# Attention score matmuls over 128 rows instead of 48 and 49, with zero rows under the stacked pieces

**Profile.** One profiled execution on the slowest core, in us unless ns is written; L12 is line 12 of the kernel. 1 busy time (PEld: TensorE's weight loads), 2 busy tenths in 40 slices (PEclk: granted clock), 3 DMA queues, 4 the chain that ended last, 5 costly groups with the idle time before them and its releaser, 6 DMA issues.

```text
span 1186.5 us, 22125 instructions
## 1 busy us (share of the span) xinstructions
PE 902.2 (76%) x5996; PEld 497.6 (42%) x6014; DVE 906.4 (76%) x4050; ACT 717.4 (60%) x1008; POOL 653.6 (55%) x371
## 2 busy tenths in 40 slices
PE   3893959687887968788796868778796878876564
PEld 2541424444443434444353434444444444434333
DVE  1316099897879788787969879786978978798997
ACT  1342576675757576575757567566756757586652
POOL 2101077582928467392837649283755829285942
PEclk9565679888888787888888788878878888889767
DMA  6211103020111102011110202011020201100000
GB/s 143 38 15 31 15 8 38 1 41 8 34 14 28 20 7 41 1 34 14 34 14 8 41 0 35 14 34 14 14 35 0 40 9 31 16 10 1 6 1 9
DMA packets 51538, 26.51 MB, mean 22 GB/s; under 512 B 5168, under 2 KB 51120, under 8 KB 51312
## 3 DMA queue, kind: packets, MB, share of 16 engines
q1 hardware_dynamic: 51504, 26.11, 13.3%
HBM read 19.93 MB, written 5.24 MB: 21 GB/s over the span
## 4 chain that ended last, share of the span: by engine, by line
PE 45%; DVE 32%; ACT 10%; issue 9%; DMA 1%; SPq 1%; POOL 1%; DVEq 1%; ACTq 0%; POOLq 0%
DVE prob L906 12%; PE misc L1123 6%; PE score L1103 6%; PE score L1073 5%; DVE late_scores L773 5%; ACT prob L636 4%; PE score L1076 4%; PE score L1105 3%; PE score L1184 3%; PE score L1196 3%; PE misc L1212 3%; PE score L1153 2%; PE misc L1125 2%; DVE cand_left L870 2%; ACT pieces_t L598 2%
## 5 line engine op out<-in xcount | busy, mean ns | idle before, releaser
L445 POOL TENSOR_TENSOR acc<-acc,prob 128x1024 f32<-128x1024 f32 x186 | 440.2, 2367 | 16.6 <-DVE prob L906 0.5
L906 DVE SCALAR_TENSOR_TENSOR prob<-score,cut,prob 128x1024 f32<-128x1024 f32 x256 | 316.7, 1278 | 33.6 <-ACT prob L636 32.4
L636 ACT ACTIVATE prob<-score,neg_lse,unit 128x1024 f32<-128x1024 f32 x256 | 299.4, 1201 | 62.6 <-PE score L1184 43.7
L1184 PE MATMUL score<-sel,pieces_t 128*128 128x512 f16 x512 | 172.5, 437 | 106.8 <-DVE prob L906 102.1
L557 ACT ACTIVATE probs<-score 128x512 f32<-128x512 f32 x192 | 112.4, 599 | 124.4 <-PE score L1105 122.3
L418 POOL TENSOR_TENSOR scale<-bounded,half_neg 128x2 f32<-128x2 f32 x16 | 11.2, 701 | 315.5 <-DVE bounded L817 315.5
L540 ACT ACTIVATE late_scores<-score 128x512 bf16<-128x512 f32 x128 | 73.7, 597 | 97.7 <-PE score L1076 97.7
L1103 PE MATMUL score<-q_stack,k_stack 49*128 49x512 bf16 x192 | 90.0, 468 | 47.5 <-DVE prob L906 23.2
L1184 PEld LDWEIGHTS score<-sel,pieces_t 128*128 128x128 f16 x512 | 44.1, 109 | 191.7 <-DVE prob L906 154.2
L788 DVE RECIPROCAL y_t<-misc 128x256 f32<-128x256 f32 x16 | 28.1, 1756 | 107.5 <-PE misc L1125 107.5
L1073 PE MATMUL score<-k_ahead,q_ahead 48*128 48x256 bf16 (+1 forms) x512 | 89.8, 287 | 26.4 <-ACT probs L557 12.7
(11 more groups left out here) (115 smaller groups left out, 1618.0 us busy)
## 6 DMA issues: line engine op xcount, KB each, us to landing
q_ahead<-q_scratch SPq DMA_DIRECT2D x96, 64.0 KB
q_stack<-q_scratch SPq DMA_DIRECT2D x96, 64.0 KB
q_scratch<-qk_piece SPq DMA_DIRECT2D x16, 192.0 KB, 2.4
xin<-x SPq DMA_DIRECT2D x16, 128.0 KB, 4.5
xres<-x SPq DMA_DIRECT2D x16, 128.0 KB, 4.9
out<-fin SPq DMA_DIRECT2D x16, 128.0 KB, 5.4
k_ahead<-qk_piece SPq DMA_DIRECT2D x96, 4.0 KB
k_stack<-qk_piece SPq DMA_DIRECT2D x96, 4.0 KB
```

Of the source, the lines that this page charges most:

```text
L445: eng.tensor_tensor(acc[:, j, :], so_far, prob[:, j * FH + h, :], ALU.add).then_inc(acc_added, 1)
L636: eng.activation(prob[:, g, :], score[g % BUFS][:, :], ACT.Exp, bias=neg_lse[:, j, h:h + 1], scale=unit[:, :]).then_inc(prob_made, 1)
L906: eng.scalar_tensor_tensor(prob[:, g, :], score[g % BUFS][:, :], cut[:, j, h:h + 1], prob[:, g, :], ALU.is_ge, ALU.mult).then_inc(prob_mas ...
L1184: ins = eng.matmul(score[g % BUFS][:, cols], pieces_t[:, j, h, :], sel[:, cols], start=True, stop=True)
```

**Timings so far.**

- median of 3 runs: 1193.2 us (1185.57 to 1194.11)
- profiled execution: 1188.38 us, span 1186.5 us
- TensorE matmuls busy: 902.2 us (76%)
- VectorE busy: 906.4 us (76%)
- ScalarE busy: 717.4 us (60%)
- GpSimd busy: 653.6 us (55%)
- mean granted TensorE clock: 0.803 of full speed
- chain that ended last: TensorE 45%, VectorE 32%, ScalarE 10%, issue 9%

**Computes.**

```python
def layernorm(x): return (x - mean(x)) / sqrt(var(x) + 1e-5)

x = L0_attn_x                                    # (16, 256, 128)
# attention: 16 query heads of width 8, one key head and one value head
qkv = layernorm(x) @ w_attn                      # (16, 256, 144)
q, k, v = qkv[..., :128], qkv[..., 128:136], qkv[..., 136:]
att = softmax(where(causal, einsum('bhqd,bkd->bhqk', q, k) / sqrt(8), -inf))
x = x + einsum('bhqk,bkd->bhqd', att, v) @ w_proj
# expert layer on the normalised x
xn = rmsnorm(layernorm(x), gamma)
sim = einsum('pbnhd,hkpd->pbnhk', xn @ wq.T, keys)   # 2 x 8 lists of 32 key scores
sx, ix = top_k(sim[0], 16); sy, iy = top_k(sim[1], 16)
scores, pk = top_k(sx[..., :, None] + sy[..., None, :], 16)    # 16 best pairs a head
indices = (ix * 32 + iy of each pair)[pk]
h = gelu(einsum('bnd,bnhkd->bnhk', xn, table_down[indices])) * softmax(scores)
out = x + einsum('bnhk,bnhkd->bnd', h, table_up[indices])
```

**Change tried.** The four stacks grow to 128 partitions. VectorE clears them once, before the first layer norm, and the DMAs that first fill `k_ahead`, `q_ahead`, `k_stack` and `q_stack` wait for that. The matmuls take `[:, ...]` of the stacks as before, so they now contract over 128 rows, of which 48 or 49 hold data and the others zero. Matmuls, their columns and all transfers stay the same in number.

```diff
--- before.py
+++ after.py
@@ -100,10 +100,10 @@
         qk_rest = sb("qk_rest", [P, 2 * T])
         v_next = sb("v_next", [P, TILES, HD])
 
-        q_stack = sb("q_stack", [STACK + 1, H, T], BF16)
-        k_stack = sb("k_stack", [STACK + 1, T], BF16)
-        q_ahead = sb("q_ahead", [STACK, H, T], BF16)
-        k_ahead = sb("k_ahead", [STACK, T], BF16)
+        q_stack = sb("q_stack", [P, H, T], BF16)
+        k_stack = sb("k_stack", [P, T], BF16)
+        q_ahead = sb("q_ahead", [P, H, T], BF16)
+        k_ahead = sb("k_ahead", [P, T], BF16)
 
 
         v_blocks = sb("v_blocks", [P, TILES, 4 * (32 + HD)])
@@ -168,6 +168,7 @@
 
         weights_in = signal("weights_in")
         wa_in = signal("wa_in")
+        stack_cleared = signal("stack_cleared")
         ident_in = signal("ident_in")
         consts_in = signal("consts_in")
         ones_in = signal("ones_in")
@@ -300,6 +301,8 @@
                 stored = held(eng, every(scratch_in, b))
                 if later(b):
                     eng.wait_ge(max_scores, used)
+                else:
+                    eng.wait_ge(stack_cleared, 4)
                 for c in range(len(K_PIECE)):
                     eng.dma_start(k_ahead[c * HD:(c + 1) * HD, :],
                                   qk_piece[D - 2 * HD:D - HD, K_PIECE[c], T:2 * T]).then_inc(ahead_in, 16)
@@ -942,6 +946,10 @@
                                   misc[1][:, 0:TILES * D], ALU.add).then_inc(fin_made, 1)
 
             def prologue():
+                for stack in (k_ahead, k_stack):
+                    eng.memset(stack[:, :], 0.0).then_inc(stack_cleared, 1)
+                for stack in (q_ahead, q_stack):
+                    eng.memset(stack[:, :, :].rearrange("p h t -> p (h t)"), 0.0).then_inc(stack_cleared, 1)
                 ln1(0)
                 eng.wait_ge(consts_in, 16)
                 eng.tensor_copy(cb[:, :], consts_f[:, 0:SEL]).then_inc(setup_dve, 1)
```

**Predicted.** TensorE was taken to bound the kernel, with gain only through its clock: 5.6 us over 14 iterations is 78 us, prologue 5 to 8, against clears up to 7; three quarters counted, 58 us, so 1135 us, range 1098 to 1176.

**After the run.** The edit saved 9.9% of the run time.

The changed kernel takes 1074.46 us (median of 4 runs, 1074.33 to 1074.99) against 1193.33 us before (4 runs, 1185.57 to 1194.11): a ratio of 0.9006, 95% interval 0.896 to 0.9051.

The account below looks back on a forecast made before the run.

Parts of the forecast that it names:

- Idle rows are part of the reason for the low clock, and zero rows count as work: In the 48- and 49-row score passes, idle rows help hold the clock at 0.50; zero rows should count as work.
- Three quarters of the sum: Discount to 58 us, because TensorE's idle spell before the fall at 522 us may still drop the clock for microseconds.
- the sum of 78 us for the loop: Loop gain before the discount: 5.6 us an iteration over 14 iterations.
- 0.75 to 0.82 us for a unit (scores, mask, two fillers) at the high level: First pass in the 520 us iteration: a unit falls from 1.30 us to this; 4 units give 2.0 us.
- The other stages in the sum of 5.6 us an iteration: Beside the 4 units: eight transposes give 0.8 us, six units of the maximum pass 1.4, weighing 1.4.
- The prologue gives 5 to 8 us, against clears of up to 7 us: Prologue gains 5 to 8 us; VectorE's clears before the first layer norm cost up to 7, partly hidden.
- VectorE allows the gain: In the loop, VectorE permits the 5.6 us an iteration, since its 1.8 us wait for the transposes goes too.
- The way to the other side: Clock follows idle spells alone, zero rows change nothing, clears delay the start by 7 us: 1200 us; slower given 0.03.

**Why the prediction was right in direction and half in size.**

The main cause of the 119 us: with 128 rows in the scores TensorE keeps its 2.4 GHz level through both score passes, the transposes and the weighing, where it ran at 1.2 GHz for some 13 us in each iteration of 68.25 us; an iteration now takes 60.26. A variant with 64 rows showed the price of the clock in one run, with the same instructions: an iteration took 74.72 us with the granted clock at 0.50 for 26 us of these stages and 61.83 us with it at 1.00 throughout them.

- **Idle rows are part of the reason for the low clock, and zero rows count as work: right.** Before, windows with TensorE busy for 2.00 of 2 us in 49-row scores stood at 0.50; after, windows as busy as these stand at 1.00. With scores, masks and fillers all cut to 49 rows the clock stayed low for 24 us on end, without an exposed weight load, and the kernel took 1239.2 us, against 1201.0 us for the kernel before; with the score stacks padded to 96 rows it took 1080.7. The Trainium skill, TensorE: Matmul & The Clock Gate, "What's actually happening", says that the clock follows how busy TensorE has been; this case's windows add that a TensorE listed as fully busy with few rows was not enough.
- **Three quarters of the sum, because the idle spell before the second pass may still drop the clock: wrong, and the step that failed first.** After the change TensorE was busy for 0.39 of 2 us just before the pass, less than the 0.53 of before, and the clock stayed at 1.00 throughout. With 96 rows the same spell did nothing to the second pass either. This discount took 20 us off the sum of 78 us for the loop, a third of the 60 us by which the forecast fell short. The fall of the clock in the second pass of before, at 522 us, had two candidates, the idle spell ahead of it and the few rows in it, and the trace of before alone could not part them.
- **0.75 to 0.82 us for a unit (scores, mask, two fillers) at the high level: mis-sized, and a term was missing.** In the second pass it took 0.55 to 0.65 us. The 0.75 us was read from the kernel before at its high clock, and it held two exposed weight loads of 0.11 us, one at each step between 49-row and 128-row matmuls. The change removes these too. The stage of six units and eight transposes gave 4.0 us instead of the 2.8 forecast, which had counted four units. The loads by themselves are the smaller part: at a high clock with exposed loads an iteration took 61.8 us, with hidden ones 60.3 us, so about 1.6 of the 8.0 us, some 20 us of the whole; that is a comparison of two kernels, and so an estimate. They also can't be counted apart: scores over 128 rows with masks over 49 brought the exposed loads and most of the clock's fall back, 1179.1 us against 1201.0 us for the kernel before.
- **The other stages in the sum of 5.6 us an iteration: mis-sized, since the rest of the second pass was left out.** The rest of the second pass and the first half of the maximum pass gave 2.4 us, where only 1.4 us for the maximum pass had been counted; the weighing gave 1.3 us, as forecast at 1.4. Together with 0.3 us behind it that is 8.0 us an iteration instead of 5.6, or 96 us instead of 67 over the twelve iterations of the steady loop.
- **The prologue gives 5 to 8 us, against clears of up to 7 us: too small a gain and too dear a clear, and the iteration behind it was mis-sized.** The clears of the two large stacks took 1.76 us each and delayed the layer norm by 2.4 us. Still the changed kernel was 6.8 us ahead at the first batch's reciprocal of the softmax sums (71.05 against 77.87 us), so some 9 us had been gained against that delay (an estimate, the sum of the two). The iteration behind it gained 12.6 us instead of 5.6: TensorE, which waits for a DMA there, began its score passes at 0.50 in both kernels, and the clock stayed low from 111.8 to 139 us before, but only from 102.4 to 108.2 us after.
- **VectorE allows the gain: right, and there is little left.** VectorE was idle for 12.6 us of an iteration before (68.26 less 55.62 busy) and for 3.6 us after (60.60 less 57.04).
- **The way to the other side, that the clock follows idle spells alone, at 1200 us**, did not come. 64 rows, close to that in time with 1202.2 us, got there by another road: exposed loads, and a clock that was low in some iterations and high in others.

What stays open: with scores over 128 rows and masks over 49, whether the few rows or the idle time at the exposed loads took the clock down. A kernel with exposed loads and only full-row matmuls was not tried.

**What to carry to other kernels.**

Where a stage is bound by TensorE and its granted clock reads 0.50 although TensorE is listed as busy, look at the rows of its matmuls: zero rows up to 128 cost one clear (2.4 us here) and no column, and took 10% off this kernel. Pad every matmul of the stage: the second pass alone gave 60 us, the maximum pass alone 16, both 119. And when the low clock is priced from spacings at the high one, take them from matmuls of the new shape, since the spacing of the old shape can hold weight loads that the new one hides.

**What the runs showed of the hardware beyond that.**

- A weight load was hidden under the matmul ahead of it between 128 and 128, 96 and 128, and 49 and 49 rows, and exposed, 0.11 us, between 48, 49 or 64 and 128 rows. The load itself took 0.10 us at 49 rows as at 128, at the high level. The Trainium skill, TensorE: Matmul & The Clock Gate, "LDWEIGHTS (loading the stationary operand)", has the duration follow the columns and not the rows, and the trace agrees. The same page, "The mechanism", says that loads overlap with matmuls in flight only when their row groups differ, and names beside that loads into a background weight buffer, which are pulled ahead too. The first doesn't hold here: the mask's 128-row load started together with a 128-row matmul, at 526.16 us, was hidden under it, and the measurement decides. Which buffer a load went to, no run here shows.
- The clock can differ between two iterations of the same loop, with the same instructions: 61.83 and 74.72 us in the kernel with 64 rows. The kernel with 128 rows stayed within 59.3 and 60.7 us over its twelve steady iterations.
- After a long wait for a DMA the clock was low at the start of the next score pass, with few rows and with 128. With 48 and 49 rows it stayed low through both passes, 22 us (111.8 to 134.1), and 5 us into the weighing; with 128 rows it was back after 6 us.
